# GpSimd's division and scaling of each weight batch, issued in four parts of 256 columns

**Trace summary.** The page is one execution under the profiler, slowest core; times in us unless marked ns, Lnnn a source line. Parts: engine busy times, 40 slices in busy tenths (PEclk is TensorE's granted clock), DMA queues, the critical chain, the costliest instruction groups (busy, mean ns, idle before and its releaser), DMA issues. The chain is left out here.

```text
span 1222.7 us, 14943 instructions
## 1 busy us (share of the span) xinstructions
PE 1110.2 (91%) x5231; PEld 660.3 (54%) x5288; DVE 823.0 (67%) x1243; ACT 444.8 (36%) x754; POOL 517.8 (42%) x468
## 2 busy tenths in 40 slices
PE   6669758678999999999999999999999999899997
PEld 6558523234864477445844477446844585454443
DVE  6999999995786348853787358744785278535423
ACT  5323434454134422443244423342344313333432
POOL 2565566555443425441542335342534253215322
PEclk9789888879999999999999999999999999899998
DMA  7201021220210011000210020000200020100000
GB/s 253 100 0 53 18 69 53 86 61 1 69 35 1 1 50 55 1 1 1 71 35 1 1 69 35 1 1 2 82 20 1 1 70 1 34 1 1 35 1 35
DMA packets 28026, 42.92 MB, mean 35 GB/s; under 512 B 1329, under 2 KB 9521, under 8 KB 27953
## 3 DMA queue, kind: packets, MB, share of 16 engines
q1 hardware_dynamic: 27952, 41.95, 10.5%
HBM read 33.55 MB, written 8.39 MB: 34 GB/s over the span
## 5 line engine op out<-in xcount | busy, mean ns | idle before, releaser
L486 PE MATMUL bank<-x3t,wgu_t 128*128 128x512 f16 x1792 | 416.3, 387 | 30.2 <-DVE ht L1167 17.1
L486 PEld LDWEIGHTS bank<-x3t,wgu_t 128*128 128x128 bf16 x1792 | 175.1, 99 | 252.2 <-DVE ht L1167 21.6
L929 POOL TENSOR_TENSOR acc<-acc,ht 128x512 f32<-128x512 f32 x120 | 152.7, 1273 | 349.0 <-ACT ht L784 348.9
L493 PE MATMUL bank<-wproj_t,hid 128*128 128x512 bf16 x967 | 235.5, 384 | 11.4 <-DVE tr L1093 7.1
L458 PE MATMUL bank<-xnt,wqkv_hi 128*128 128x512 f32 x768 | 197.5, 401 | 7.9 <-DVE tr L1093 6.8
L1167 DVE TENSOR_TENSOR ht<-ht,bank 128x512 f32<-128x512 f32 x128 | 86.5, 676 | 173.4 <-PE bank L486 136.1
L493 PEld LDWEIGHTS bank<-wproj_t,hid 128*128 128x128 f16 x1024 | 101.1, 99 | 130.3 <-DVE tr L1093 7.6
L458 PEld LDWEIGHTS bank<-xnt,wqkv_hi 128*128 128x128 f32 x768 | 146.9, 193 | 38.8 <-issue 7.0
L778 ACT ACTIVATE hid<-ht 128x512 f16<-128x512 f32 x128 | 80.6, 629 | 209.3 <-DVE ht L1167 209.3
L1172 DVE TENSOR_TENSOR hid<-ht,hid 128x512 f16<-128x512 f32 x128 | 103.0, 805 | 72.1 <-ACT hid L778 72.0
L784 ACT ACTIVATE ht<-ht,grow 128x512 f32<-128x512 f32 x120 | 86.6, 722 | 126.6 <-DVE hid L1172 126.6
(11 more groups left out here) (166 smaller groups left out, 1268.6 us busy)
## 6 DMA issues: line engine op xcount, KB each, us to landing
raw_q<-in_L_ffn_w_gate_up_dram SPq DMA_DIRECT2D x32, 256.0 KB, 2.8
xn<-in_L_attn_x_dram SPq DMA_DIRECT2D x7, 1024.0 KB, 5.1
x<-in_L_attn_x_dram SPq DMA_DIRECT2D x7, 1024.0 KB, 6.5
out_dram<-xn SPq DMA_DIRECT2D x7, 1024.0 KB, 8.7
raw_q<-in_L_ffn_w_proj_dram SPq DMA_DIRECT2D x16, 256.0 KB, 2.8
raw_a<-in_L_attn_W_qkv_dram SPq DMA_DIRECT2D x4, 768.0 KB, 8.3
xn<-in_L_attn_x_dram SPq DMA_DIRECT2D x4, 256.0 KB, 3.5
raw_out<-in_L_attn_W_out_dram SPq DMA_DIRECT2D x1, 1024.0 KB, 12.5
```

The costliest lines, as they stand in the source:

```text
L486: last = pe.matmul(bank[:], wgu_t[:, k, first_row:first_row + P], x[:, part, k], start=(n == 0), stop=(n == 2 * KD - 1))
L493: last = pe.matmul(ps[4 + t][:], hid[:, part, k % HR, t * P:(t + 1) * P], wproj_t[:, k], start=(k == 0 and part == 0), stop=(k == MT - 1 a ...
L929: pool.tensor_tensor(acc[:], acc[:], ht[:, m % 2], ALU.add).then_inc(acc_done, 1)
```

**Old kernel.**

| what | us |
|---|---|
| median of 3 runs (lowest, highest) | 1225.24 (1223.32, 1225.73) |
| the profiled execution, its own time | 1224.94 |
| its span | 1222.7 |
| busy over the span: TensorE, VectorE, GpSimd, ScalarE | 1110.2, 823.0, 517.8, 444.8 |
| `divide` L863, 24 of 128x1024, most of them | 1.90 each |
| `scale_back` L869, 24 of 128x1024, most of them | 1.89 each |
| L1002, VectorE, 24 of 128x16: least, mean | 0.17, 0.59 |
| L1034 on the tiles own, VectorE, 11 of 128x1024: least, mean, most | 0.68, 1.10, 2.39 |
| L1034 on the tiles set, VectorE, 4 of 128x1024: least, mean, most | 0.68, 1.80, 2.37 |
| L929 `add_square`, GpSimd, 128x512 | 1.27 each |

**Reference program.**

```python
def _L0_attn_ref(x, W_qkv, W_out):            # x is (4, 1024, 512), 16 heads of 32
    q, k, v = jnp.split(x @ W_qkv.T, 3, axis=-1)
    q, k = phi(q), phi(k)                      # elu + 1, by head
    kv_cumsum = jnp.cumsum(k * v, axis=2)
    k_cumsum = jnp.cumsum(k, axis=2)
    out = q * kv_cumsum / (q * k_cumsum + EPS)
    return out @ W_out.T * HD ** (-0.5)

def ternary_quant(w_fp32, g=64):
    w = w_fp32.astype(jnp.bfloat16)
    w_g = w.reshape(-1, g)
    scale = jnp.clip(jnp.mean(jnp.abs(w_g), axis=-1, keepdims=True), 1e-08, None)
    q = jnp.clip(jnp.round(w_g / scale), -1, 1)
    w_hat = (q * scale).reshape(w.shape)
    return w + (w_hat - w)

def _L0_ffn_ref(x, w_gate_up, w_proj):         # w_gate_up (4096, 512), w_proj (512, 2048)
    gate, up = jnp.split(x @ ternary_quant(w_gate_up).T, 2, axis=-1)
    return rms_norm(silu(gate) * up) @ ternary_quant(w_proj).T

x = x + _layernorm(_L0_attn_ref(_layernorm(x), W_qkv, W_out))
x = x + _layernorm(_L0_ffn_ref(_layernorm(x), w_gate_up, w_proj))
```

**Modification.** Both GpSimd operations of a batch are issued as four instructions of 128x256 in place of one of 128x1024. Each counts its semaphore up by one, so VectorE waits for four times the count; it still starts on a batch when the whole of it is there.

```diff
+        PARTS = 4
...
-            def grouped(a):
-
-                return a[:].rearrange("p (g e) -> p g e", e=GROUP)
-
-            def spread(a):
-
-                return a.unsqueeze(2).to_broadcast([P, QG, GROUP])
+            def part(a, p):
+
+                return a[:, p * QW // PARTS:(p + 1) * QW // PARTS].rearrange("p (g e) -> p g e", e=GROUP)
+
+            def spread(a, p):
+
+                groups = a[:, p * QG // PARTS:(p + 1) * QG // PARTS]
+                return groups.unsqueeze(2).to_broadcast([P, QG // PARTS, GROUP])
...
-                pool.tensor_tensor(grouped(yq), grouped(wb), spread(grs[:, b % 3]), ALU.mult).then_inc(q_y, 1)
+                for p in range(PARTS):
+                    pool.tensor_tensor(part(yq, p), part(wb, p), spread(grs[:, b % 3], p), ALU.mult).then_inc(q_y, 1)
...
-                pool.tensor_tensor(grouped(yq), grouped(yq), spread(gsc[:, b % 3]), ALU.mult).then_inc(q_wh, 1)
+                for p in range(PARTS):
+                    pool.tensor_tensor(part(yq, p), part(yq, p), spread(gsc[:, b % 3], p), ALU.mult).then_inc(q_wh, 1)
...
-                dve.wait_ge(q_y, b + 1)
+                dve.wait_ge(q_y, PARTS * (b + 1))
...
-                dve.wait_ge(q_wh, b + 1)
+                dve.wait_ge(q_wh, PARTS * (b + 1))
```

**Outcome.** The kernel now needs 0.65% less time.

| | us |
|---|---|
| kernel before, median of 5 runs | 1223.32 |
| changed kernel, median of 5 runs | 1216.08 |
| ratio, changed to before | 0.9935, 95% interval 0.9923 to 0.9947 |
| span of the profiled execution, before and after | 1222.7, 1215.0 |

A forecast was written before the change was run, and what follows sets the result against it. The prediction took VectorE to bound the start stage, the only stage changed: 25 us of relief less 12 us lost to waiting for GpSimd gives 13 us. It forecast 1212 us, range 1196 to 1229.

The forecast's parts named there:

- What bounds the stage, and the hold: Start stage: VectorE bounds it, busy 29.59 of 30 us; some operations wait out the running GpSimd instruction, some 50 us held.
- The relief: Start stage: VectorE time freed by seams between smaller GpSimd instructions, put at 25 us of some 50 us held.
- The four operations that the prediction had summed: Start stage, held VectorE time: L1018 about 13 us, L1028 about 8, L1034 9, L1002 10.
- The added GpSimd time: Start stage, GpSimd: three extra instructions at 0.15 us, 0.45 us more for each of 48 operations, 22 us in all.
- The loss by waiting: Hidden-tile loop of the start stage: VectorE waits for GpSimd instead, losing about half of the freed time, 12 us.
- this chain: In a hidden-tile loop round, scaling, division and rounding follow one another: 6.8 us, about the shortest rounds before the change.
- The sum: Start stage: 25 us freed less 12 us lost, so 13 us faster; later steps untouched.

**Why the prediction was right in direction, and which of its terms were off.**

The names of VectorE's operations on a batch: the group scale (128x16, on which the reciprocals and so the division hang), the row scale (128x2), the clip and the rounding behind the division, the difference to the weight behind `scale_back`. Held time is what an instruction lasts beyond its shortest.

**What bounds the stage, and the hold: right.** The prediction was that VectorE bounds the start stage, that some of its operations are held until the running GpSimd instruction ends, and that a seam between two GpSimd instructions lets one in. With four instructions in each of the two operations VectorE's held time fell from 69.2 to 53.9 us (the prediction had counted some 50 held before), and the kernel from 1223.32 to 1216.08 us. That the place of the seams matters, and not the number of instructions or the time that they add, was shown by two kernels with the same instructions in another order: with three parts of 64 columns ahead of one of 832 the kernel took 1224.59 us, no gain, and with the 832 columns first 1217.70 us. In the traces the `tensor_reduce` over 128x1024 stays between 1.20 and 1.22 us in all 24 batches, whatever runs on GpSimd beside it, while a 128x2 `tensor_tensor` ranged from 0.16 to 1.48. This agrees with the Trainium skill, page "SBUF — State Buffer", section "Who interferes with whom": GpSimd and VectorE share a pair of ports, whoever issues first has it for its whole instruction, VectorE instructions in a 2-port mode contend for it, and so do those with two SBUF inputs when the GpSimd instruction reads SBUF, and `tensor_reduce` does not.

**The relief, forecast as 25 us: the term that was off.** The four operations that the prediction had summed gave more than that: group scale 6.7 us, row scale 10.0, difference 7.9, rounding 6.0, together 30.6. But each hold was counted as if it stood alone. The clip, hardly held before, is now held 7.9 us more, nearly all of it because the division lasts longer and ends next to GpSimd's addition of squares, which then holds the clip (1.47 us in place of 0.42), and other lines 7.4 more. The net relief was 15.3 us.

**The added GpSimd time, forecast as 0.45 us for each operation and 22 us in all: the term was right for an undisturbed operation and half of the whole.** Four parts take 2.32 us where one instruction took 1.89, so 0.43 us. But the seam works both ways. Where VectorE gets in, the next part waits for it: the division took 3.2 or 3.7 us in many batches, and 73.1 us in all against 46.3, and `scale_back` 62.9 against 48.3. That is 41.4 us more.

**The loss by waiting, forecast as 12 us: right in kind.** VectorE's waiting grew by 8.3 us, nearly all of it for GpSimd (6.6 to 14.8), as nine times the clip now waits for the last part of the division. The prediction had put this chain at 6.8 us, about the shortest rounds of the hidden-tile loop; the shortest rounds before were 5.3, 5.6 and 6.2 us, and after 6.1, 7.0 and 7.0.

**The sum.** The forecast 25 - 12 = 13 us became 15.3 - 8.3 = 7.0 us on VectorE, 7.2 us in the medians, inside the range and 4 us above the predicted time. In part that is luck: both terms came out smaller than forecast, and as one is taken from the other, the misses partly cancel.

**What the prediction did not see: the two halves are not alike.** It treated the holds, and the cost, of both operations alike. With `scale_back` alone in four parts the kernel took 1214.77 us, ratio 0.9924 (0.9907 to 0.9940) against 0.9935 (0.9923 to 0.9947) for the full change, so the parts of the division add nothing that can be measured on top; in the traces the start stage ends at 296.98 us before, at 291.27 with the full change and at 287.77 with `scale_back` alone in parts. With the division alone in parts the kernel took 1218.47 us. Each half brings a gain by itself, 9.2 and 5.5 us, but they don't add up: beside a `scale_back` in parts, what the division's parts relieve goes into VectorE's waiting, 28.4 us with both in parts, 21.0 with `scale_back` alone and 20.1 before.

**The main cause.** VectorE, which bounds the start stage, loses less time held behind a running GpSimd instruction: 53.9 us in place of 69.2. The hold on which most hangs is that of the group scale. Before the change, from some 150 us on (start us, duration us):

```profile
267.30 1.89 POOL L869 TENSOR_TENSOR yq_own<-yq_own,gsc 128x1024 bf16<-128x1024 bf16 x1 [0.36 <-DVE yq_own L1028]
...
268.38 0.84 DVE L1002 TENSOR_SCALAR gsc<-grs 128x16 bf16<-128x16 f32 x1
269.26 0.25 DVE L1004 RECIPROCAL grs<-gsc 128x16 f32<-128x16 bf16 x1
...
269.59 1.91 POOL L863 TENSOR_TENSOR yq_set<-wb_set,grs 128x1024 bf16<-128x1024 bf16 x1 [0.40 <-DVE grs L1004]
...
269.77 1.76 DVE L1018 TENSOR_SCALAR shrink<-row_bound 128x2 int32<-128x2 int32 x1
```

The group scale of the next batch arrives 1.08 us into `scale_back` (nine batches are like this) and is held to the end of it, 0.84 us in place of 0.17. The division hangs on it through the reciprocals, so GpSimd stands still for 0.40 us, and where a row scale follows it falls on the division and is held, 1.76 us. With a seam soon after the group scale arrives, the whole chain to the row scale runs under `scale_back`, and the 0.4 us that the parts add to it fill the gap of 0.40 us, which costs nothing. GpSimd stood still like this 12 times in the kernel before, never in the three kernels with a seam in `scale_back` behind the arrival (four parts in both, in `scale_back` alone, and 832 columns first: 1216.08, 1214.77 and 1217.70 us), and 11 to 14 times in the four others (1218.47 to 1224.59 us). With two parts of 512 columns the seam, at 1.04 us, is past when it arrives, and the kernel took 1220.17.

**How far that is shown.** The order of the third fastest and the fourth is not clear of the noise (1217.70 against 1218.47 us, with ratios of 0.9949 and 0.9957 and intervals that overlap). And the group scale does not explain the whole gain. Of the 5.7 us by which the start stage ends earlier, 3.2 are already there when VectorE begins the group scale that it began at 148.7 us before, and up to that one `scale_back` had held none. The row scale (4.9 us held before, 1.0 after), the difference (4.8 and 2.7) and the rounding (2.3 and 1.2) gave the relief there. In the other half of the stage the group scale gives 7.0 us (8.0 and 1.0 held), and the clip and the waiting for GpSimd take more than that back (7.4 and 8.2 us). No kernel changed the place of the seams in `scale_back` alone, so what the group scale is worth by itself is read from the traces.

**Second causes.** With the row scale freed by one early seam in the division the kernel took 1219.18 us, a gain of 4.8; VectorE's held time fell only by 3.0 us for the 12.8 freed. The row scale and the relief of the difference (5.6 us held instead of 16.7) fit the gain of the division alone. How the gain of that run divides between the two was not tried. Nor was it tried to change the order of the addition of squares, so its part in the hold of the clip is read from the traces only.

**What to carry to other kernels.**

Where an engine's instructions have greatest durations of several times their least, add up the excess by line and ask which instruction of the other engine each ended with; but weigh a hold by what hangs on it and by what the freed instruction runs into next, not by its length: 12.8 us freed at the row scale bought 4.8 us, and 7.0 at the group scale with 6.2 at the row scale, freed by parts of `scale_back` alone, bought 9.2. Put the seam just after the held instruction arrives, and only in the operation that it meets, for splitting costs the split engine twice, by the added instructions and by its own waits at the seams. Where the split engine was standing still behind the hold, the first of these costs is free.

**What was not expected of the hardware.**

- A seam doesn't always let the waiting instruction in. In the changed kernel a difference that started 0.08 us behind the first part of a division stood through all four parts:

```profile
279.42 2.32 POOL L866 TENSOR_TENSOR yq_own<-wb_own,grs 128x256 bf16<-128x256 bf16 x4
279.50 2.79 DVE L1038 TENSOR_TENSOR yq_set<-yq_set,wb_set 128x1024 bf16<-128x1024 bf16 x1 [4.94 <-POOL yq_set L873]
```

  In other batches one with the same lag was let in after the first part and took 1.08 us. No run here says what makes the difference.
- GpSimd's multiplication with a spread operand took 0.29 us for 64 columns, 0.61 for 256, 1.04 for 512, 1.57 for 832 and 1.89 for 1024. Back to back four parts of 256 took 2.32 us, so each added instruction costs 0.14 us, less than the 0.20 us of the smallest one alone.
